# Routed experts: first layer turned, its weights loaded per tile, adds to two buffers

### What does this kernel compute?

```
logits = xf @ Wr + br                      # 6144 x 8, xf = layernorm of the attention's output
topk_w, topk_idx = top_k(logits, 2);  topk_w = softmax(topk_w)
gate = sum(one_hot(topk_idx, 8) * topk_w)  # 6144 x 8, two entries per row
h = relu(einsum('th,ehf->etf', xf, W1) + b1)   # W1: 8 x 256 x 512
y = einsum('etf,efh->eth', h, W2) + b2         # W2: 8 x 512 x 256
out = attention_output + einsum('te,eth->th', gate, y)
```

### What was edited?

In the experts' first layer the parts are exchanged: W1's 128x128 blocks are the weights that stay, and the turned x moves past them with 128 columns. H then comes out turned, with its 512 hidden units on the partitions, four blocks of 128 beside each other in a PSUM bank. So `turn_h` is gone, b1 has one value per partition, and ScalarE adds it in the relu, in four operations of 128 columns. VectorE only copies the tile's four b1 columns (`b1_now`) instead of adding b1.

W1 is no longer held in SBUF for all experts, and `route` no longer loads it; SP loads the tile's expert from DRAM into a ring of four (`load_w1`), after that slot's `up`. b1 is loaded as 4 columns instead of being spread.

The adds of even tiles go to acc_d, those of odd tiles to a second DRAM buffer, acc2_d, each with its own semaphore, so an add waits for the one two tiles before. acc2_d is zeroed in `vandermonde` by GpSimd. The last block copies acc_d to the output, and then GpSimd adds acc2_d onto it with eight accumulating DMAs, each after its copy.

```diff
--- before.py
+++ after.py
...
+        zero = sb("v_zero", [P, SEQ // P * D])
+        zero_ready, zeroed = sem("v_zero_ready"), sem("v_zeroed")
...
+                pool.memset(zero[:], 0.0).then_inc(zero_ready, 1)
+                pool.wait_ge(zero_ready, 1)
+                pool.wait_ge(loaded_c, 16 * NB)
+                for b in range(NB):
+                    pool.dma_start(acc2_d[SEQ * b:SEQ * b + SEQ, :].rearrange("(p t) d -> p (t d)", p=P), zero[:]).then_inc(zeroed, 16)
+                pool.wait_ge(zeroed, 16 * NB)
...
                     load(b)
-                    sp.dma_start(w1[:, b], io["W1"][b].rearrange("(c p) f -> p c f", p=P)).then_inc(weights_in, 16)
-                    sp.dma_start(b1[:, b], io["b1"][b].unsqueeze(0).to_broadcast([P, FF])).then_inc(weights_in, 16)
+                    sp.dma_start(b1[:, b], io["b1"][b].rearrange("(c p) -> p c", p=P), allow_slow_non_contiguous=True).then_inc(weights_in, 16)
                     sp.dma_start(w2[:, b], io["W2"][b].rearrange("(c p) f -> p c f", p=P)).then_inc(weights_in, 16)
                     sp.dma_start(b2[:, b], io["b2"][b].unsqueeze(0).to_broadcast([P, D])).then_inc(weights_in, 16)
-                sp.wait_ge(weights_in, 4 * NE * 16)
+                sp.wait_ge(weights_in, 3 * NE * 16)
...
+        w1, b1_now = sb("e_w1", [P, RING, KC, FF]), sb("e_b1_now", [P, RING, FC])
+        hT, y = sb("e_hT", [P, 2, FF]), sb("e_y", [P, RING, D])
...
+                def load_w1(j, n):
+                    ex = sp.value_load(at(exp_i, j), min_val=0, max_val=NE - 1)
+                    sp.dma_start(w1[:, n], io["W1"][bass.ds(ex, 1)].rearrange("o (c p) f -> p (o c) f", p=P)).then_inc(w1_in[n], 16)
+
                 for n in range(RING):
                     load(n, n)
+                    load_w1(n, n)
 
                 def tile(j, n):
                     if more(j, RING):
                         hold(sp, xt_done, j + 1)
                         hold(sp, gate_ready, j + 1)
                         load(j + RING, n)
+                        hold(sp, h_done, j + 1)
+                        load_w1(j + RING, n)
...
-                def up(j, q, ex):
+                def up(j, n):
+                    q = n % 2
+                    pe.wait_ge(w1_in[n], (j >> 2) * 16 + 16)
                     pe.wait_ge(xT_ready, j + 1)
-                    wait(pe, h_ready, j - 1)
-                    for c in range(KC):
-                        last = pe.matmul(H[:, q, :], xT[:, q, P * c:P * c + P], w1[:, bass.ds(ex, 1), c, :], start=(c == 0), stop=(c == KC - 1))
+                    wait(pe, hT_ready, j - 1)
+                    for f in range(FC):
+                        for c in range(KC):
+                            last = pe.matmul(H[:, q, P * f:P * f + P], w1[:, n, c, P * f:P * f + P], xT[:, q, P * c:P * c + P], start=(c == 0), stop=(c == KC - 1))
                     last.then_inc(h_done, 1)
-
-                def turn_h(j, q):
-                    pe.wait_ge(h_ready, j + 1)
-                    wait(pe, hT_ready, j - 1)
-                    for c in range(FC):
-                        last = pe.transpose(HT[:, q, P * c:P * c + P], h[:, q, P * c:P * c + P], ident[:])
-                    last.then_inc(ht_done, 1)
...
+                    up(j, n)
                     if not (isinstance(j, int) and j == 0):
                         down(j - 1, 1 - q, expert(j - 1))
-                    turn_h(j, q)
...
-                def relu_h(j, q):
-                    act.wait_ge(ht_done, j + 1)
+                def relu_h(j, n):
+                    q = n % 2
+                    act.wait_ge(b1_ready, j + 1)
+                    act.wait_ge(h_done, j + 1)
                     wait(act, y_done, j - 1)
-                    act.activation(hT[:, q, :], HT[:, q, :], ACT.Relu).then_inc(hT_ready, 1)
+                    for f in range(FC):
+                        last = act.activation(hT[:, q, P * f:P * f + P], H[:, q, P * f:P * f + P], ACT.Relu, bias=b1_now[:, n, f:f + 1], scale=1.0)
+                    last.then_inc(hT_ready, 1)
...
                     hold(pool, y_ready, j + 1)
-                    if not (isinstance(j, int) and j == 0):
-                        hold(pool, added, j * 16)
-                    pool.indirect_dma_start(out=acc_d, out_offset=bass.IndirectOffsetOnAxis(ap=row_i[:, n:n + 1], axis=0),
-                                            in_=y[:, n, :], in_offset=None, compute_op=ALU.add).then_inc(added, 16)
+                    q = n % 2
+                    if not (isinstance(j, int) and j < 2):
+                        hold(pool, added[q], (j >> 1) * 16)
+                    pool.indirect_dma_start(out=(acc_d, acc2_d)[q], out_offset=bass.IndirectOffsetOnAxis(ap=row_i[:, n:n + 1], axis=0),
+                                            in_=y[:, n, :], in_offset=None, compute_op=ALU.add).then_inc(added[q], 16)
 
                 loop(pool, tile)
-                pool.wait_ge(added, NT * 16)
+                for q in range(2):
+                    pool.wait_ge(added[q], NT // 2 * 16)
...
-                def bias_h(j, q):
+                def bias_h(j, n):
                     ex = v.value_load(at(exp_i, j), min_val=0, max_val=NE - 1)
-                    v.wait_ge(h_done, j + 1)
-                    wait(v, ht_done, j - 1)
-                    v.tensor_tensor(h[:, q, :], H[:, q, :], b1[:, bass.ds(ex, 1), :].rearrange("p o f -> p (o f)"), ALU.add).then_inc(h_ready, 1)
+                    wait(v, hT_ready, j - RING + 1)
+                    v.tensor_copy(b1_now[:, n, :], b1[:, bass.ds(ex, 1), :].rearrange("p o f -> p (o f)")).then_inc(b1_ready, 1)
 
                 def bias_y(j, n):
                     q = n % 2
                     ex = v.value_load(at(exp_i, j), min_val=0, max_val=NE - 1)
                     v.wait_ge(y_done, j + 1)
-                    wait(v, added, (j - RING + 1) * 16)
...
-                        hold(v, added, (j - RING + 1) * 16)
+                        hold(v, added[n % 2], ((j - RING) >> 1) * 16 + 16)
...
+            copied = [sem(f"copied{b}") for b in range(NB)]
+            summed = sem("summed")
+
+            def rows(d, b):
+                return d[SEQ * b:SEQ * b + SEQ, :].rearrange("(p t) d -> p (t d)", p=P)
+
+            def place(b):
+                return out[b].rearrange("(p t) d -> p (t d)", p=P)
+
             @block.sync
             def _(sp):
-                copied = sem("copied")
                 for b in range(NB):
-                    sp.dma_start(out[b].rearrange("(p t) d -> p (t d)", p=P), acc_d[SEQ * b:SEQ * b + SEQ, :].rearrange("(p t) d -> p (t d)", p=P)).then_inc(copied, 16)
-                sp.wait_ge(copied, 16 * NB)
+                    sp.dma_start(place(b), rows(acc_d, b)).then_inc(copied[b], 16)
+
+            @block.gpsimd
+            def _(pool):
+                for b in range(NB):
+                    pool.wait_ge(copied[b], 16)
+                    pool.dma_start(place(b), rows(acc2_d, b), accum_op=ALU.add, max_dma_last_dim=6144).then_inc(summed, 16)
+                pool.wait_ge(summed, 16 * NB)
```

More of the change, by code:

```diff
@@ L66, in link, with vandermonde @@
         self.eng.wait_ge(self.sem, self.base + self.mark(ins))
-def vandermonde(nc, sem, io, ident, img_d, wq, wk, wv, wr, br, loaded):
+def vandermonde(nc, sem, io, ident, img_d, acc2_d, wq, wk, wv, wr, br, loaded):
     AN, BN = 4, 64
@@ L779, in route @@
 def route(nc, sem, io, ident, img_d, oT_d, xs_d, acc_d, h1, run, base, exp_i, src_i, tail_i, held_by, wo, wr, br, weights, weights_in):
-    w1, w2, b1, b2 = weights
+    w2, b1, b2 = weights
     with ExitStack() as ctx:
@@ L1129, in tile_table, with experts @@
     return v.scalar_tensor_tensor(out=src_i[:], in0=e[:], scalar=float(STRIDE), in1=start[:], op0=ALU.mult, op1=ALU.add)
-def experts(nc, sem, ident, xs_d, acc_d, exp_i, src_i, held_by, weights):
+def experts(nc, sem, io, ident, xs_d, acc_d, acc2_d, exp_i, src_i, held_by, weights):
     RING = 4
-    w1, w2, b1, b2 = weights
+    w2, b1, b2 = weights
     with ExitStack() as ctx:
@@ L1144, in experts @@
         gate, row_i = sb("e_gate", [P, RING]), sb("e_row_i", [P, RING], U32)
-        h, hT, y = sb("e_h", [P, 2, FF]), sb("e_hT", [P, 2, FF]), sb("e_y", [P, RING, D])
+        w1, b1_now = sb("e_w1", [P, RING, KC, FF]), sb("e_b1_now", [P, RING, FC])
+        hT, y = sb("e_hT", [P, 2, FF]), sb("e_y", [P, RING, D])
         X = ctx.enter_context(nc.psum_tensor("ps_ex", [P, 2, 512], F32))
         H = ctx.enter_context(nc.psum_tensor("ps_eh", [P, 2, 512], F32))
-        HT = ctx.enter_context(nc.psum_tensor("ps_et", [P, 2, 512], F32))
         Y = ctx.enter_context(nc.psum_tensor("ps_ey", [P, 2, 512], F32))
[L1150 to L1153, removed]
+        x_in, w1_in = ([sem(f"e_{n}_in{q}") for q in range(RING)] for n in ("x", "w1"))
+        xt_done, xT_ready, h_done, b1_ready, hT_ready, y_done, y_ready = (
+            sem(f"e_{n}") for n in ("xt_done", "xT_ready", "h_done", "b1_ready", "hT_ready", "y_done", "y_ready"))
```

(15 more changed lines are left out.)

6 lines of the change are left out of this document (2 added, 4 removed).

### What does the profiler show before the change?

One profiled execution on the slowest core, in us unless ns is written; L12 is line 12 of the kernel. 1 busy time (PEld: TensorE's weight loads), 2 busy tenths in 40 slices (PEclk: granted clock), 3 DMA queues, 4 the chain that ended last, 5 costly groups with the idle time before them and its releaser, 6 DMA issues. The chain is left out here.

```text
span 2581.1 us, 58052 instructions
## 1 busy us (share of the span) xinstructions
PE 2165.1 (84%) x20292; PEld 1197.0 (46%) x20293; DVE 1835.8 (71%) x3303; ACT 1005.5 (39%) x2156; POOL 878.9 (34%) x764
## 2 busy tenths in 40 slices
PE   0457999999999999999999989858787499999993
PEld 0433444444444444444444444347676266555551
DVE  8439999999999999999999989913334344444441
ACT  1024655555556555555555545501111021111110
POOL 0042254263362452543534424011333333333331
PEclk6579999999999999999999999978887699999996
DMA  2122333323333333333333332257774233333334
GB/s 45 50 66 52 91 93 90 103 82 99 105 81 92 103 94 90 97 95 95 97 87 93 89 91 82 75 153 241 227 234 145 78 62 54 54 54 54 54 54 116
DMA packets 211318, 246.14 MB, mean 95 GB/s; under 512 B 55712, under 2 KB 180128, under 8 KB 210976
## 3 DMA queue, kind: packets, MB, share of 16 engines
q1 hardware_dynamic: 178848, 204.01, 29.7%
q0 software_dynamic: 19584, 26.62, 5.1%
q10 hardware_dynamic: 12672, 12.58, 1.5%
HBM read 99.53 MB, written 68.06 MB: 65 GB/s over the span
## 5 line engine op out<-in xcount | busy, mean ns | idle before, releaser
L621 ACT ACTIVATE a_prob<-ps_s,a_nmax 128x768 f32<-128x768 f32 x768 | 685.8, 897 | 625.1 <-DVE a_nmax L740 625.1
L740 DVE TENSOR_REDUCE a_nmax<-ps_s 128x1 f32<-128x768 f32 x768 | 697.6, 949 | 98.9 <-PE ps_s L553 88.1
L746 DVE STREAM_TRANSPOSE a_probT<-a_prob 128x768 f32<-128x768 f32 x768 | 698.9, 951 | 14.3 <-ACT a_prob L621 14.3
L553 PE MATMUL ps_s<-a_kT,a_qT 64*128 64x384 f32 x3072 | 627.9, 523 | 89.0 <-ACT a_prob L621 76.6
L560 PE MATMUL ps_o<-a_probT,a_vrep 32*64 32x384 f32 x12288 | 563.3, 492 | 30.3 <-DVE a_probT L746 29.7
L553 PEld LDWEIGHTS ps_s<-a_kT,a_qT 64*128 64x128 f32 x3072 | 262.0, 188 | 433.0 <-ACT a_prob L621 297.2
L682 POOL TENSOR_TENSOR a_o<-a_o,a_invrow 128x1536 f32<-128x1536 f32 x32 | 110.5, 3453 | 874.1 <-DMA a_invrow<-inv_d 861.0
L560 PEld LDWEIGHTS ps_o<-a_probT,a_vrep 32*64 32x64 f32 x12288 | 244.8, 132 | 321.8 <-issue 132.5
L440 POOL TENSOR_TENSOR a_prod<-a_raw,a_table 128x384 f32<-128x384 f32 x312 | 303.3, 1006 | 56.2 <-ACT a_raw L613 52.6
L1266 POOL DMA_INDIRECT acc_d<-e_y,e_row_i x104 | 161.4, 1552 | 367.4 <-DMA acc_d<-e_y,e_row_i 322.4
L906 PE MATMUL ps_ra<-wo,r_oT 128*128 128x256 f32 x768 | 195.5, 413 | 39.6 <-DMA r_oT<-oT_d 24.9
(11 more groups left out here) (202 smaller groups left out, 1506.6 us busy)
## 6 DMA issues: line engine op xcount, KB each, us to landing
a_qT<-a_qp SPq DMA_DIRECT2D x512, 96.0 KB, 2.2
a_vrep<-a_vraw SPq DMA_DIRECT2D x512, 48.0 KB, 2.0
a_invrow<-inv_d SPq DMA_DIRECT2D x64, 384.0 KB, 5.1
oT_d<-a_o SPq DMA_DIRECT2D x32, 768.0 KB, 3.5
r_oT<-oT_d SPq DMA_DIRECT2D x192, 128.0 KB
e_x<-xs_d SPq DMA_DIRECT2D x104, 132.0 KB
ew<-in_L_ffn_W_dram SPq DMA_DIRECT2D x16, 512.0 KB
a_kT<-a_kp SPq DMA_DIRECT2D x128, 48.0 KB, 2.4
```

Of the source, the lines that this page charges most:

```text
L553: last = pe.matmul(S[:, s % 2, r, 0:HALF], qT[rows, par, 2 * hp + c, P * t:P * t + P], kT[rows, par, :], start=True, stop=True)
L621: act.activation(prob[:, s % RING, :].rearrange("p (r k) -> p r k", r=2), S[:, s % 2, :, 0:HALF], ACT.Exp, bias=nmax[:, s % RING:s % RING ...
L740: v.tensor_reduce(nmax[:, s % RING:s % RING + 1], S[:, s % 2, :, 0:HALF], AX.XY, ALU.max, negate=True).then_inc(max_ready, 1)
L746: v.transpose(turned(par, s), prob[:, s % RING, :]).then_inc(t_ready, 1)
```

### How long did it take before?

| | us |
|---|---|
| median of 3 runs | 2588.57 |
| lowest and highest run | 2587.09, 2595.82 |
| profiled execution | 2583.26 |
| its span | 2581.1 |

### Faster or slower?

The edit saved 3.6% of the run time.

The changed kernel takes 2491.44 us in the median (2489.69 to 2501.87, 8 runs) where the kernel before, run beside it, takes 2584.92: a ratio of 0.9639 with a 95% interval of [0.9621, 0.9656]. The forecast was 2514 us, range 2470 to 2600. The profiled execution took 2493.74 us, its span is 2492.0.

What follows compares the result with a forecast made beforehand. The prediction took the chain of adds into acc_d to bound the kernel: 2583.3 - 110 (experts' loop) - 8 (router) + 44 (last sum) = 2509, and with 5.3 us from profile to median 2514 us, range 2470 to 2600.

Steps and rivals of the forecast that it cites:

- The bound: Experts' loop: adds into acc_d set 4.865 us per tile, TensorE's own pace 4.10, so 0.77 from the adds alone.
- The tile: Experts' loop on TensorE: 3.74 us plus 0.06 for register load and branch, 3.80 per tile, gaining 110 us.
- Rival 3: Experts' loop: weight loads don't hide behind 128 columns, `up` 3.46 us, tile 5.41, time 2681 us; chance 0.03.
- VectorE, ScalarE, GpSimd, SP: Experts' loop: their work fits in 3.80 us per tile: VectorE some 3.0, four relus 0.6 to 1.5, GpSimd's issue 1.55.
- The DMA term: Experts' loop: x, add and W1 take 3.2 to 3.3 of 3.80 us of all engines, fitting at 85%.
- rival 1: Experts' loop: full DMA engines stall TensorE, idle time put down to issue; tile 5.0 to 6.3 us, 2660; chance 0.16.
- rival 2: Experts' loop: DMA slows but doesn't stall, 4.1 to 4.45 us per tile, 2545 to 2582 us; chance 0.14.
- Rival 4: Experts' loop: the two chains of adds don't run beside each other, pace stays 4.87 us, time 2625; chance 0.05.
- The router: Router's loop: losing W1 and broadcast b1 loads shortens the stretch with scatters, 8 us off, ends 0 and 16.
- Zeroing: Start of the kernel: zeroing acc2_d costs nothing, covered from 40 to 90 us; without that cover 19 us and the issues.
- The sum: Last block: accumulating transfers 38 us plus 6 for GpSimd's block end, 44 us added, ends 19 and 58.
- Rival 5: Last block: the sum is dear, 104 + 6 us in place of 44, so 2580 us; chance 0.06.

Runs made afterwards that it cites:

- experiment 1: Kernel before with only the second buffer (zeroing, two chains of adds, last sum), TensorE's work as before: 2559.33 us, ratio 0.9896.
- experiment 2: Kernel after with one buffer and one chain of adds, without zeroing and sum, so the shorter tile alone: 2591.18 us, ratio 1.0015.
- experiment 9: Kernel of experiment 1 with the experts' loop turned once in eight tiles instead of once in four: 2534.93 us.
- experiment 3: Kernel after with W1 loaded twice per tile, the second time into a buffer that nothing reads: 2498.36 us, ratio 0.9661.
- experiment 4: Kernel after with W1 loaded four times per tile, three into buffers that nothing reads: 2782.07 us.
- experiment 5: Kernel after with the eight loads of b1 in four-byte pieces issued ahead of the router's image loop instead of inside it: 2508.09 us.
- Experiment 6: Kernel after with two more loads of W1 (1.05 MB) per image in the router's loop, into a buffer that nothing reads: 2506.23 us.
- experiment 7: Kernel after with the last sum's accumulating transfers in pieces of 1 KB instead of 6 KB: 2506.84 us.

### Why was the prediction right and where it missed?

**The bound: right, its distance not.** The chain of adds set the pace, with TensorE's tile right behind it. Experiments 1 and 2 take this apart: the loop falls by 59.0 us with the buffer alone, by nothing (11.5 us longer) with the shorter tile alone, and by 118.5 with both. So the adds alone were worth 0.57 us a tile and not 0.77: the 4.10 us, read from two early tiles, leave out the turn of the loop (experiment 9). The forecast's sum doesn't use this term.

**The tile: right, 0.09 us too long.** `up` at 0.111 us a pair is the 0.112 taken from the logits, and 0.22 + 1.79 + 1.73 = 3.74 is within 0.03 of the measured 3.715; in the body of the loop the intervals are 3.73 on average, and only the last ones are shorter (down to 1.98 us). The 0.06 us added for the register load and the branch was the miss: no such time shows in the tile. That is 9 us of the 23 by which the forecast was too high. The granted clock stayed at 1.00. Rival 3 falls. The Trainium skill's rule that a weight load overlaps with a matmul only where their row groups differ stands in TensorE: Matmul & The Clock Gate, section The mechanism, and not in the section that the prediction names. It doesn't describe this stream, in which full-height loads come every 0.111 us, and of 383 us passes are busy for 380.82 and loads for 354.39.

**VectorE, ScalarE, GpSimd, SP: right.** None ends a wait of TensorE. The four relus take 1.14 us per tile (mean of one 0.368 us, lines by form), inside 0.6 to 1.5.

**The DMA term: right in its verdict, wrong in its reading.** "It fits at 85%" is what the share shows (0.86), but it isn't 85% of what the engines can carry. The step that failed is adding shares: 0.32 x 4.865 us of packet time for x and the add was put beside W1's 1.6 to 1.75 us as if it were the engines' time. W1's price was about right (0.524 MB at 372 GB/s are 1.4 us); x and the add at the same rate are 0.7 us, not 1.56. With it go the premises of rivals 1 and 2, which had 0.30 together: 344 GB/s in experiment 3 neither stalled nor slowed TensorE. DMA does slow the loop at 2.36 MB a tile (experiment 4), three times what the change moves; but there TensorE's waits are put down to x's loads, the way of rival 2, and not to issue, the sign that the prediction gave for rival 1.

**The two chains run beside each other: right.** Rival 4 falls: no add waits for an add.

**The router: 8 us were not there.** The two traces differ by 2.5 us up to the first add, which is within what this stretch varies by itself (experiment 5), so no gain is shown. The step that failed is the price of 3.0 us per MB taken off the stretch with scatters; of the prediction's ends, 0 is the one that the runs bear out. Experiment 6 puts 1.05 MB back in per image and the step stays, experiment 5 takes the small pieces out and it stays. In the windows of the earlier trace rows the share fell from 1.04 to 0.84 and 0.85, and TensorE gets 5.16 and 4.11 us of work done in 8 where it got 4.83 and 1.56; the mean step is 34.5 us where it was 34.6 all the same. The granted clock in these windows is 0.55 and 0.77 (0.53 and 0.75 before). What does set the stretch wasn't tried.

**Zeroing: right in its cost, not in its cover.** Its issues lie between 10.0 and 14.4 us, and its bytes went ahead of the window that the prediction named: from 0 to 40 us the DMA share is 0.75 where it was 0.37, and from 40 to 90 us it stays at 0.00 as in the earlier trace rows. The router's first projection starts at 1721.3 us where it was 1721.0.

**The sum: 32 us and not 44.** Two terms missed. The 38 us for the transfers were 32, since I leaned towards the adds' 8.3 us per MB, a price of an add alone on the engines; experiment 7 shows that small pieces aren't what makes it dear. And the 6 us of GpSimd's block end came only at the end of the experts' block, whose DMAs are indirect (that this is the reason isn't isolated): in the last block, with plain accumulating DMAs, it is 2464.4 + 26.4 = 2490.8 at the latest landing, and the span ends at 2492.0. Rival 5 falls. By the Trainium skill (DMA: Bandwidth & Descriptors, section Anatomy of one DMA) the eight transfers would be some 16 us, an estimate that counts the 2 us once; the trace shows 32, twice that, for accumulating transfers from DRAM to DRAM.

**From the profile to the median.** Before, the median of the runs shown stood 5.3 us above the profiled execution, and I carried this over; after, it stands 2.3 below. Of the forecast's 23 us too much, these are 8: 2514 - 9 (tile) - 12 (sum) + 5 (up to the first add) - 8 = 2490. That the stretch up to the first add was forecast 5 us too short hid a part of the other three terms, which were 29 us too long; that is luck.

### What carries over to other kernels?

Two bounds that lie close behind each other have to be moved together: of the whole gain the second buffer alone gave less than a third, since its sum takes back 32 of its 59 us, and the shorter tile alone none. Before a term is paid for a second copy and its sum, ask what the wait really protects: here two tiles of one expert can't collide, and without the second buffer and its sum the ratio is 0.956, and with the adds made straight into the output 0.947, where the change has 0.964. Judge the room on the DMA engines by GB/s against a stretch that is full, not by the share of packet time. Before a few microseconds of a stretch are read as a gain, see how far the same stretch varies in kernels that leave it alone.

### What did the runs show of the hardware that was not expected?

- A DMA share of 0.86 at 205 GB/s left room for 344 GB/s at the same pace of TensorE; the share then reads 1.06, and at the limit of 372 GB/s 1.07.
- An accumulating DMA from DRAM to DRAM adds 31.8 us for 6.29 MB in 6 KB pieces, and 1 KB pieces make the block 56.3 us long where it is 52.7 to 55.0.
- The experts' block, in which GpSimd issues indirect DMAs, ends some 6 us after the last has landed, with or without a block behind it (10.4 and 10.2 us after the last issue); behind the plain accumulating DMAs of the last block it is 1.2 us.
- The turn of a loop cost 0.77 us with TensorE's work as before (experiments 1 and 9); in the kernel after every fourth interval is longer by some 0.04 us only.
